# Layer 2 of a graph network kernel: the next step's vector products stand in another place of the step, and the sorting matmuls move 76 columns

## The chip, the cores and the metric

The kernel runs on one core of a Trainium2 chip. The metric is the time of one execution on the device in microseconds (us). The engines named below are PE (TensorE, matmuls; PEld is its loading of weights), DVE (VectorE), ACT (ScalarE), POOL (GpSimd) and SP (SyncE, which here issues DMAs).

## The reference

A graph with 12,500 nodes of 16 features and 412,500 edges goes through two message-passing layers. In each layer an MLP turns the 48 attributes of an edge into a small matrix, that matrix is applied to the features of the edge's sender, and the results are averaged over the edges of each receiver and normalised. Cut to the second layer, which the change touches:

```python
rhat = edge_vec / (norm(edge_vec) + 1e-12);  sh1 = rhat * sqrt(3.0)
w = relu(edge_attr @ w1 + b1) @ w2 + b2
wa = w[:, :256].reshape(E, 16, 16);  wb = w[:, 256:].reshape(E, 4, 16)
s = s0[dst];  v = v0[dst]                       # v: E x 4 x 3
path_a = einsum('ei,eij->ej', s, wa)
path_b = einsum('eic,ec,eij->ej', v, sh1, wb) / sqrt(3.0)
msg = (path_a + path_b) / sqrt(20.0)
node1 = seg_mean(msg, src, N)
return bn_scalar(node1)
```

The product of `v` with `sh1` summed over the three coordinates c, four numbers per edge, is what the text calls the vector products of a step.

## The kernel before

The edges are cut into 403 steps of 1,024 edges (8 tiles of 128). `edge_layer` runs once for each layer; in the path taken here (`by_mail`) each engine has its own program, a `body(s)` called for each step by `every_step`: three steps written out, then a hardware loop that holds two steps, then four written out. Engines meet only through semaphores, and each engine does its instructions in program order, so the order of the calls in `body` is the order of the work.

In a step s of layer 2, PE does: the edge products 0 and 1 (`edge_product`, line 1405), the second sort of step s-2 (`sort_messages(.., 1)`, line 1422), the key product of s+1 (line 1390), the edge products 2 and 3, the hidden product of s+1 (line 1336), `pick_slots` of s+2 (lines 1363 and 1369), and the first sort of s-1. A sort is 20 matmuls, each with a 128x128 one-hot matrix as weights and `SORTED` columns of the message parts moving, five groups of four that accumulate into one PSUM bank. Of the columns, `RC` are read afterwards: 88 in layer 1 and 50 in layer 2.

DVE does in the same step: `choose(s, 0)` and `choose(s, 1)` (line 1672: the edge products in PSUM times the factors of the edge), the rest part of the messages of s-1 (line 1689), `slots` and `place` of s+2 (lines 1642 and 1648: one-hot matrices for `pick_slots`), the low part of s-1 (line 1694), `positions(s-1, 0)` (line 1704: the one-hot matrices of a sort), `join_keys(s, 0)` (line 1680), `choose(s, 2)` and `choose(s, 3)`, `join_keys(s, 1)`. In layer 2 there follow `factors` of s+1 (line 1654) and `edge_vectors` of s+1, which is two instructions: `vector_products` (line 1568, writes `vdot`) and `vector_inputs` (line 1575, a sum over `vdot` into the tile `factor`). The second waits for the semaphore of the first, `vdot_done`, and the first `choose` of the next step waits for that of the second, `vectors_done`:

```python
def choose(s, j):
    if j == 0:
        dve.wait_ge(factors_set, s.n + 1)
        if not first:
            dve.wait_ge(vectors_done, s.n + 1)
    dve.wait_ge(weights_ready, PAIRS * s.n + j + 1)
    after(dve, reduced, 2 * s.n + j // 2 - 1)
```

An edge product j waits until `choose` has read the bank of product j-2 (`weights_used`). A first sort waits for `positions` (`hot_ready`), and each sort for ACT's copy of the sort before it out of `sort_ps` (`boxed`; `fill_box`, lines 1205 and 1206). ACT also copies keys, vectors and slots out of PSUM and does the relu. POOL scatters the boxes to DRAM (line 1088); SP loads attributes, windows, `place_row` and the one-hot rows that layer 1 stored (`hots`). In layer 1, DVE has in the same places `vector_messages` (line 1580) between the first two `choose`, and a second `positions` at the step's end. After the 403 steps of a layer the boxes are read back and summed per receiver (line 1453, `tally`).

Of the kernel before, what the change touches and what calls it, by code (L numbers as in the profile page):

```python
# [95 lines left out]
TAIL = ROOM - LEAST  # L96
F1, F2 = NS + NV * XYZ, NS
RC1, RC2 = 3 * F1 + 4, 3 * F2 + 2
SORTED = 100
HOTS = PAIRS * SLOTS * P  # L100
PER_CHUNK, CHUNKS_IN = 5, 6
BATCH = 5
# [610 lines left out]
def edge_layer(nc, a, dram, keep, total, layer):  # L713

    first = layer == 1
# [6 lines left out]
    SW = ROW if first else COLS2  # L722
    mail = dram["mail1"] if first else dram["mail2"]
    F, RC = (F1, RC1) if first else (F2, RC2)
    PARTS = 3 * F + (1 if first else 0)
    W = F + 1 if first else F
    CW = NEAR if first else NEAR + NV
# [4 lines left out]
    with ExitStack() as ctx:  # L732
# [215 lines left out]
        with nc.Block() as block:  # L948
# [585 lines left out]
            def _(dve):  # L1534
# [29 lines left out]
                def vector_products(s, of, here, count):  # L1564

                    dve.wait_ge(here, count)
                    after(dve, vectors_done, s.n)
                    nc.vector.tensor_tensor(
                        vdot[:], of.rearrange("p t (j c) -> p t j c", c=XYZ),
                        s.cols(unit).unsqueeze(2).to_broadcast([P, TILES, NV, XYZ]),  # L1570
                        ALU.mult).then_inc(vdot_done, 1)

                def vector_inputs(s, to):
                    dve.wait_ge(vdot_done, s.n + 1)
                    nc.vector.reduce_sum(to, vdot[:], AX_X).then_inc(vectors_done, 1)  # L1575
# [10 lines left out]
                def by_mail():  # L1586
# [58 lines left out]
                    def place(s):  # L1645
                        dve.wait_ge(window_in[s.odd], (s.half + 1) * 3 * 16)
                        after(dve, slots_picked, s.n - 1)
                        nc.vector.tensor_scalar(at_place[:, s.odd, :], place_row[:, s.odd, :],
                                                by_part[:, 3:4], None, ALU.is_equal).then_inc(placed, 1)

                    def factors(s):

                        after(dve, weights_used, PAIRS * (s.n - 1))
                        nc.vector.tensor_tensor(
                            factor[:, s.odd, :, 0:NEAR],
                            s.cols(keep["near"]).unsqueeze(2).to_broadcast([P, TILES, NEAR]),
                            ramp[:, 0:NEAR].unsqueeze(1).to_broadcast([P, TILES, NEAR]),
                            ALU.is_equal).then_inc(factors_set, 1)

                    def edge_vectors(s):  # L1660
                        vector_products(s, vectors[:, s.odd, :, :], vectors_ready, s.n + 1)
                        vector_inputs(s, factor[:, s.odd, :, NEAR:CW])

                    def choose(s, j):
# [6 lines that stand above are left out]
                        by_tile = factor[:, s.odd, :, :].rearrange("p (h j) c -> p h j c", h=2)[:, :, j, :]  # L1671
                        nc.vector.tensor_tensor(  # L1672
                            keyed[:, j // 2, :, j % 2, :, :],
                            edge_ps[:, j % 2, :, :].rearrange("p h (o c) -> p h o c", c=CW),
                            by_tile.unsqueeze(2).to_broadcast([P, 2, OUT, CW]), ALU.mult).then_inc(weights_used, 1)
# [32 lines left out]
                    def body(s):  # L1708
                        choose(s, 0)
                        if first and s.has_prev:  # L1710
                            vector_messages(s.prev(), reduced, 2 * s.n, parts)
                        choose(s, 1)
                        if s.has_prev:
                            message_rest_part(s.prev())
                        if s.later(2):
                            slots(s.later(2))
                            if not first:
                                place(s.later(2))
                        if s.has_prev:
                            message_low_part(s.prev())  # L1720
                            positions(s.prev(), 0)
                        join_keys(s, 0)
                        choose(s, 2)
                        choose(s, 3)
                        join_keys(s, 1)
                        if s.has_next:
                            factors(s.next())
                            if not first:
                                edge_vectors(s.next())
                        if first and s.has_prev:  # L1730
                            positions(s.prev(), 1)

# [24 lines left out]
                            place(s)  # L1757
                    factors(Step(0, 0))
                    if not first:
                        edge_vectors(Step(0, 0))  # L1760
                    every_step(dve, body)
                    if first:
                        vector_messages(LAST, reduced, 2 * STEPS, parts)
# [387 lines left out]
```

## Time and profile before

| | |
|---|---|
| median of 3 executions | 8155.0 us (8152.99 to 8168.82) |
| profiled execution: its own time | 8165.01 us |
| its span, first to last instruction | 8163.0 us |
| busy PE / DVE / ACT / POOL | 85% / 89% / 48% / 22% |
| steps of layer 2 | from about 4393 to about 7060 us of the span |
| mean granted TensorE clock | 0.982 of 2.4 GHz |

The span has four stretches that matter: layer 1's steps up to about 3330 us, its tally up to about 4380 us, layer 2's steps, and layer 2's tally. Busy shares over the whole span mix these; the stretch that the change touches has to be read by itself. In the timelines a row merges like instructions that follow one another; the busy time of a row runs to the end of its last instruction, and the next row of the same engine may start before that, since instructions of an engine overlap a little.

### The profile page before, as it was taken

Reading aid. Unit: us, or ns where it says so; the run is one execution under the profiler, and the core shown is the slowest. Engines: PE = TensorE matmul, PEld = TensorE weight load, DVE = VectorE, ACT = ScalarE, POOL = GpSimd, SP = SyncE. Lnnn points to the kernel's source line nnn. Section 1 sums busy time; section 2 is a strip of 40 time slices with the busy share of each in tenths; the row PEclk is TensorE's granted clock in tenths of the full one; section 3 lists DMA queues with packets and bytes.
Section 4 is the critical chain, followed back from the end, with each engine's and each line's share of the span. In section 5 each row is a group of like instructions: output and inputs, shape, how many; then the busy total and the mean of one; then the engine's idle time right before and its main releaser. Section 6 shows DMA issues by size and latency. Waiting matters only on the chain. (4 is left out here: it accounts for less than half of the span.)

```text
span 8163.0 us, 317467 instructions
## 1 busy us (share of the span) xinstructions
PE 6957.1 (85%) x97278; PEld 4415.8 (54%) x97278; DVE 7239.0 (89%) x22202; ACT 3929.2 (48%) x9204; POOL 1773.2 (22%) x2436
## 2 busy tenths in 40 slices
PE   1783888888888888888885999999999999888887
PEld 1311666666666665333333777777777777533332
DVE  7798999999999998787886999999999999887887
ACT  0000444444444445888881333333333333588887
POOL 0000333333333332000001333333333333200000
PEclk9999999999999999999997999999999999999999
DMA  4003555555555554222223666666666666411111
GB/s 169 2 1 138 181 186 186 186 185 181 186 187 186 186 187 159 78 80 78 78 78 115 196 196 196 196 195 196 196 196 196 196 196 196 128 46 45 46 46 43
DMA packets 633610, 1166.14 MB, mean 143 GB/s; under 512 B 312398, under 2 KB 315821, under 8 KB 632394
## 3 DMA queue, kind: packets, MB, share of 16 engines
q1 hardware_dynamic: 568205, 1020.74, 41.1%
q0 software_dynamic: 64480, 142.48, 4.9%
q14 instruction: 165, 1.35, 0.1%
q10 hardware_dynamic: 720, 0.92, 0.0%
q8 instruction: 40, 0.66, 0.0%
HBM read 729.13 MB, written 434.15 MB: 143 GB/s over the span
## 5 line engine op out<-in xcount | busy, mean ns | idle before, releaser
L1088 POOL DMA_INDIRECT mail<-arena,dest_idx x1612 | 1595.8, 990 | 3367.8 <-ACT arena L1206 3334.8
L1453 PE MATMUL weight_ps<-arena 128*85 128x500 bf16 (+1 forms) x7500 | 1865.4, 381 | 251.2 <-ACT arena L1242 160.0
L1746 DVE TENSOR_SCALAR arena<-ramp,number 128x500 bf16<-128x500 f16 x6000 | 1691.4, 347 | 385.2 <-PE weight_ps L1453 294.2
L1422 PE MATMUL sort_ps<-parts,arena 128*128 128x100 bf16 x32240 | 1727.5, 207 | 340.2 <-DVE arena L1704 298.3
L1422 PEld LDWEIGHTS sort_ps<-parts,arena 128*128 128x128 bf16 x32240 | 1537.1, 96 | 508.0 <-issue 474.1
L1704 DVE TENSOR_SCALAR arena<-ramp,pos 128x640 bf16<-128x640 f16 x4836 | 1585.5, 391 | 0.0
L1672 DVE TENSOR_TENSOR arena<-weight_ps,factor 128x240 f32<-128x240 f32 (+1 forms) x3224 | 1322.7, 441 | 215.1 <-DVE factor L1575 186.0
L1453 PEld LDWEIGHTS weight_ps<-arena 128*85 128x85 bf16 (+1 forms) x7500 | 733.9, 112 | 1361.0 <-issue 919.8
L1405 PE MATMUL weight_ps<-arena,hidden 64*128 64x120 f32 (+1 forms) x12896 | 1334.8, 319 | 95.9 <-DVE arena L1672 60.2
L1181 ACT ACTIVATE hidden<-hid_ps,b_sb 128x512 f32<-128x512 f32 x806 | 553.8, 687 | 1783.4 <-PE hid_ps L1336 1783.4
L1205 ACT COPY dest_idx<-dest 128x1 uint32 (+1 forms) x1612 | 308.7, 192 | 1921.7 <-PE sort_ps L1422 1839.9
L1680 DVE TENSOR_REDUCE parts<-arena 128x80 f32<-128x480 f32 (+1 forms) x1612 | 1180.3, 732 | 27.7
L1405 PEld LDWEIGHTS weight_ps<-arena,hidden 64*128 64x128 f32 x12896 | 975.2, 186 | 263.7 <-issue 145.1
L1238 ACT ACTIVATE off_by<-ramp,number 128x500 bf16<-128x500 f16 x1500 | 1050.3, 700 | 119.1 <-DVE number L1739 81.8
L1242 ACT ACTIVATE arena<-off_by 128x500 bf16<-128x500 bf16 x1500 | 929.7, 620 | 88.3 <-PE weight_ps L1453 22.2
L1336 PE MATMUL hid_ps<-attr,w_sb 64*64 64x512 f32 x3224 | 876.0, 620 | 0.0
L1206 ACT CAST arena<-sort_ps 128x440 bf16<-128x440 f32 (+1 forms) x1612 | 708.1, 439 | 0.0
L1390 PE MATMUL key_ps<-slot_nodes,key_w 128*64 128x24 bf16 x29016 | 601.3, 181 | 6.1 <-DMA key_w<-turned_parts 4.1
L1390 PEld LDWEIGHTS key_ps<-slot_nodes,key_w 128*64 128x64 bf16 x29016 | 525.2, 113 | 72.9 <-issue 7.3
L1940 POOL MEMSET ones_n<- 125x128 f32 x2 | 0.4, 206 | 2161.0 <-POOLq L2093 2161.0
L1197 ACT COPY arena<-key_ps 128x480 f32<-128x480 f32 (+1 forms) x806 | 420.2, 521 | 96.7 <-PE key_ps L1390 19.7
L1363 PEld LDWEIGHTS comb_ps<-at_slot,window 128*96 128x96 bf16 x806 | 96.4, 120 | 668.3 <-issue 668.3
(218 smaller groups left out, 4281.6 us busy)
## 6 DMA issues: line engine op xcount, KB each, us to landing
hots<-arena SPq DMA_DIRECT2D x403, 640.0 KB
arena<-hots SPq DMA_DIRECT2D x403, 640.0 KB
attr<-in_attr SPq DMA_DIRECT2D x1612, 96.0 KB
place_row<-place_rows SPq DMA_DIRECT2D x403, 256.0 KB
arena<-mail SPq DMA_DIRECT2D x150, 550.0 KB, 3.6
arena<-mail SPq DMA_DIRECT2D x150, 312.5 KB, 2.9
mail<-arena,dest_idx POOLq DMA_INDIRECT x1612, 3.9
window<-node SPq DMA_DIRECT2D x403, 33.0 KB
```

Of the source, the lines that this page charges most:

```text
L1088: nc.gpsimd.indirect_dma_start(mail[:, :], bass.IndirectOffsetOnAxis(dest_idx[:, 2 * s.odd + c:2 * s.odd + c + 1], 0), box[:, 2 * s.odd + ...
L1238: nc.scalar.activation(off_by[:, m % 2, :], ramp[:, 0:IN_BUCKET], ACT.Square, bias=number[:, k % 2, at:at + 1], scale=-1.0).then_inc(sprea ...
L1242: nc.scalar.activation(spread_hot[:, m % 2, BATCH - 1, :], off_by[:, m % 2, :], ACT.Relu, bias=1.0, scale=-1.0).then_inc(spread_by_act, 1)
L1336: mm = nc.tensor.matmul(hid_ps[lo:lo + HID, :], w1[lo:lo + HID, :], attr[lo:lo + HID, s.odd, :], start=True, stop=True)
L1390: mm = nc.tensor.matmul(key_ps[HID * h:HID * h + HID, o * PAIRS * NEAR:(o + 1) * PAIRS * NEAR], key_w2[:, o, :], slot_nodes[:, s.odd, h * ...
L1405: mm = nc.tensor.matmul(edge_ps[:, j % 2, h, :], hidden[rows_of, s.odd, j * P:(j + 1) * P], node_key[rows_of, s.odd, j, :], start=True, st ...
L1422: mm = nc.tensor.matmul(sort_ps[:, k * SORTED:(k + 1) * SORTED], one_hot[:, c * (1 + s.odd), t, k * P:(k + 1) * P], upper[:, s.odd, c * PA ...
L1453: mm = nc.tensor.matmul(tally_ps[0:PARTS, odd, 0:IN_BUCKET], mail_in[:, k % 3, i * BATCH + j, 0:PARTS], spread_hot[:, m % 2, j, :], start= ...
L1672: nc.vector.tensor_tensor(keyed[:, j // 2, :, j % 2, :, :], edge_ps[:, j % 2, :, :].rearrange("p h (o c) -> p h o c", c=CW), by_tile.unsqu ...
L1680: nc.vector.reduce_sum(parts[:, s.odd, :, 0:OUT].rearrange("p (h g j) o -> p h g j o", h=2, g=2)[:, :, g, :, :], keyed[:, g, :, :, :, :], ...
L1704: ins = nc.vector.tensor_scalar(one_hot[:, c * (1 + s.odd), t, :], ramp[:], s.cols(pos, c * PAIRS + t, 1), None, ALU.is_equal)
L1746: ins = nc.vector.tensor_scalar(spread_hot[:, m % 2, j, :], ramp[:, 0:IN_BUCKET], number[:, k % 2, i * BATCH + j:i * BATCH + j + 1], None, ...
```

## The change

In layer 2, `factors` and the product of the next step's vectors (now `turn_vectors`) stand behind the second `choose` of a step, and the sum over the coordinates (now `sum_vectors`) behind `place`. In layer 1 nothing moves. `SORTED`, the number of columns that a sorting matmul moves, is 100 in layer 1 as before and 76 in layer 2; the tile `parts` shrinks with it.

```diff
-SORTED = 100
@@ edge_layer
     F, RC = (F1, RC1) if first else (F2, RC2)
+    SORTED = 100 if first else 76
@@ by_mail on DVE
-                    def edge_vectors(s):
+                    def turn_vectors(s):
                         vector_products(s, vectors[:, s.odd, :, :], vectors_ready, s.n + 1)
+
+                    def sum_vectors(s):
                         vector_inputs(s, factor[:, s.odd, :, NEAR:CW])
@@ body(s)
                         choose(s, 1)
+                        if not first and s.has_next:
+                            factors(s.next())
+                            turn_vectors(s.next())
                         if s.has_prev:
                             message_rest_part(s.prev())
                         if s.later(2):
                             slots(s.later(2))
                             if not first:
                                 place(s.later(2))
+                        if not first and s.has_next:
+                            sum_vectors(s.next())
                         if s.has_prev:
                             message_low_part(s.prev())
                             positions(s.prev(), 0)
@@
                         choose(s, 3)
                         join_keys(s, 1)
-                        if s.has_next:
+                        if first and s.has_next:
                             factors(s.next())
-                            if not first:
-                                edge_vectors(s.next())
                         if first and s.has_prev:
                             positions(s.prev(), 1)
@@ ahead of the steps
                     if not first:
-                        edge_vectors(Step(0, 0))
+                        turn_vectors(Step(0, 0))
+                        sum_vectors(Step(0, 0))
```

DVE's program of one whole step of layer 2, from its two first `choose` to those of the next step, was this before (the columns are line, instruction, output and inputs; `arena<-weight_ps,factor` is a `choose`, `parts<-arena` a `join_keys`, `arena<-ramp,pos` are the `positions`):

```order
L1672 TENSOR_TENSOR arena<-weight_ps,factor 128x2x160 x2
L1689 TENSOR_TENSOR parts<-parts 128x8x16
L1642 TENSOR_SCALAR at_slot<-slot_row,by_part 128x48
L1648 TENSOR_SCALAR at_place<-place_row,by_part 128x1024
L1694 TENSOR_TENSOR parts<-parts 128x8x16
L1704 TENSOR_SCALAR arena<-ramp,pos 128x640 x4
L1680 TENSOR_REDUCE parts<-arena 128x2x2x16
L1672 TENSOR_TENSOR arena<-weight_ps,factor 128x2x160 x2
L1680 TENSOR_REDUCE parts<-arena 128x2x2x16
L1654 TENSOR_TENSOR factor<-near,ramp 128x8x6
L1568 TENSOR_TENSOR vdot<-vectors,unit 128x96
L1575 TENSOR_REDUCE factor<-vdot 128x8x4
```

The same step of the changed kernel on DVE:

```order
L1674 TENSOR_TENSOR arena<-weight_ps,factor 128x2x160 x2
L1654 TENSOR_TENSOR factor<-near,ramp 128x8x6
L1568 TENSOR_TENSOR vdot<-vectors,unit 128x96
L1691 TENSOR_TENSOR parts<-parts 128x8x16
L1642 TENSOR_SCALAR at_slot<-slot_row,by_part 128x48
L1648 TENSOR_SCALAR at_place<-place_row,by_part 128x1024
L1575 TENSOR_REDUCE factor<-vdot 128x8x4
L1696 TENSOR_TENSOR parts<-parts 128x8x16
L1706 TENSOR_SCALAR arena<-ramp,pos 128x640 x4
L1682 TENSOR_REDUCE parts<-arena 128x2x2x16
L1674 TENSOR_TENSOR arena<-weight_ps,factor 128x2x160 x2
L1682 TENSOR_REDUCE parts<-arena 128x2x2x16
```

The same instructions are there; three of them moved from the end of the step to its front half, and three others now stand between the product into `vdot` and the sum that reads it.

On PE, in the loop of layer 2, the sort rows read like this in the changed kernel, and nothing changes its place:

```order
L1422 MATMUL sort_ps<-parts,arena 128x76 x20
L1390 MATMUL key_ps<-slot_nodes,key_w_2 64x24 x32
```

## Rows read from the trace of the kernel before

**Rows 1.** Busy time by stretch (us, with counts), TensorE clock, DMA share, GB/s
```profile
785.00:3330.00 2545.00, 2205.94 (x40961) 1619.39 (x40958) 2467.03 (x7980) 1131.01 (x2982) 870.36 (x1207) 0.99 0.54 180
...
4500.00:7000.00 2500.00, 2394.77 (x44442) 1788.80 (x44439) 2294.51 (x6458) 919.13 (x3038) 840.32 (x1140) 1.00 0.67 196
```

**Rows 2.** Groups, 4500 to 7000 us: count, busy us, mean ns, idle before
```profile
L1672 DVE TENSOR_TENSOR arena<-weight_ps,factor 128x320 f32<-128x320 f32 x1518 | 668.8, 481 | 179.4 <-DVE factor L1575 179.4
L1680 DVE TENSOR_REDUCE parts<-arena 128x64 f32<-128x640 f32 x760 | 618.2, 813 | 13.1
```

**Rows 3.** DVE timeline of two steps: start us, us, instruction, count, idle before
```profile
5001.95 0.89 DVE L1672 TENSOR_TENSOR arena<-weight_ps,factor 128x320 f32<-128x320 f32 x2 [0.63 <-DVE factor L1575]
5002.76 0.28 DVE L1689 TENSOR_TENSOR parts<-parts 128x128 f32<-128x128 f32 x1
...
5003.74 1.37 DVE L1704 TENSOR_SCALAR arena<-ramp,pos 128x640 bf16<-128x640 f16 x4
5005.03 0.81 DVE L1680 TENSOR_REDUCE parts<-arena 128x64 f32<-128x640 f32 x1
5005.76 0.87 DVE L1672 TENSOR_TENSOR arena<-weight_ps,factor 128x320 f32<-128x320 f32 x2
5006.67 0.82 DVE L1680 TENSOR_REDUCE parts<-arena 128x64 f32<-128x640 f32 x1
5007.40 0.20 DVE L1654 TENSOR_TENSOR factor<-near,ramp 128x48 f32<-128x48 f16 x1
5007.52 0.25 DVE L1568 TENSOR_TENSOR vdot<-vectors,unit 128x96 f32<-128x96 f32 x1
5007.80 0.25 DVE L1575 TENSOR_REDUCE factor<-vdot 128x32 f32<-128x96 f32 x1
5008.37 0.89 DVE L1672 TENSOR_TENSOR arena<-weight_ps,factor 128x320 f32<-128x320 f32 x2 [0.31 <-DVE factor L1575]
...
5015.12 0.49 DVE L1672 TENSOR_TENSOR arena<-weight_ps,factor 128x320 f32<-128x320 f32 x1 [0.64 <-DVE factor L1575]
```

**Rows 4.** PE timeline of the same two steps
```profile
5000.61 1.07 PE L1422 MATMUL sort_ps<-parts,arena 128*128 128x100 bf16 x20
5001.60 0.68 PE L1390 MATMUL key_ps<-slot_nodes,key_w 128*64 128x24 bf16 x32
5002.59 0.94 PE L1405 MATMUL weight_ps<-arena,hidden 64*128 64x160 f32 x8 [0.30 <-DVE arena L1672]
...
5004.53 0.75 PE L1369 MATMUL comb_ps<-window,at_place 128*128 128x12 bf16 x24
5005.35 1.07 PE L1422 MATMUL sort_ps<-parts,arena 128*128 128x100 bf16 x20
5006.38 0.94 PE L1405 MATMUL weight_ps<-arena,hidden 64*128 64x160 f32 x8
5007.25 1.09 PE L1422 MATMUL sort_ps<-parts,arena 128*128 128x100 bf16 x20
...
5013.78 0.39 PE L1422 MATMUL sort_ps<-parts,arena 128*128 128x100 bf16 x5
```

**Rows 5.** Groups of matmuls, 4500 to 7000 us: mean ns of one is last before the bar
```profile
L1422 PE MATMUL sort_ps<-parts,arena 128*128 128x100 bf16 x15186 | 813.7, 207 | 35.9
...
L1369 PE MATMUL comb_ps<-window,at_place 128*128 128x12 bf16 x9120 | 283.8, 168 | 0.0
```

**Rows 6.** Timeline of PEld: the weight loads of one sort
```profile
5005.32 0.95 PEld L1422 LDWEIGHTS sort_ps<-parts,arena 128*128 128x128 bf16 x20
```

**Rows 7.** DVE timeline in layer 1: a product of vectors and what follows it
```profile
1512.41 0.25 DVE L1580 TENSOR_TENSOR parts<-parts,unit 128x96 f32<-128x96 f32 x1
1512.58 0.40 DVE L1672 TENSOR_TENSOR arena<-weight_ps,factor 128x240 f32<-128x240 f32 x1
```

**Rows 8.** SP's waits, 4500 to 7000 us: total, times, longest
```profile
SPq L955 <- PE hid_ps L1336: 767.9, 380, 2.3
```

**Rows 9.** PE timeline near the start of layer 2's steps
```profile
4409.58 1.44 PE L1405 MATMUL weight_ps<-arena,hidden 64*128 64x160 f32 x8
```

**Rows 10.** The stretch around it, with its granted clock
```profile
4405.00:4410.00 5.00, 4.99 (x71) 3.23 (x69) 2.66 (x8) 1.33 (x4) 0.00 (x0) 0.50 0.71 243
```

## The prediction

> **What bounds the kernel now.** I read the busy time by stretch first. The change touches only the 403 steps of layer 2. In the 2,500 us from 4500 to 7000, PE is busy for 2394.77 us (96%) and DVE for 2294.51 us (92%), at a granted clock of 1.00 [rows 1]. Neither is plainly the bound, so the length of a step comes next: `join_keys` runs twice a step and 760 times in that stretch, so 380 steps take 2,500 us, 6.58 us each [rows 2].
>
> Then the timelines of both engines over the same two steps. They are a pair because the loop holds two steps; DVE's pair runs from 5001.95 to 5015.12, which is 13.17 us [rows 3]. In it DVE stands still only ahead of a step's first `choose`: 0.63 or 0.64 us where the loop turns, 0.31 us in its middle, and what it waits for is its own sum into `factor`. Over the stretch that is 179.4 us, all under that one name [rows 2]. Everything else on DVE follows without a gap. PE's pair, from 5000.61 to 5013.78, is also 13.17 us [rows 4]. PE waits once in it, 0.30 us ahead of the edge products 2 and 3, and for a `choose`. So DVE sets the pace: a closed ring of its own work (12.22 us a pair) plus two waits for itself (0.31 and 0.64, together 0.95 us). PE follows 0.30 us a pair behind that limit. The reader should see that both numbers matter: taking away only DVE's wait would gain 0.15 us a step and then meet PE.
>
> **Part 1, DVE's order.** Nothing is added or removed; three instructions move. The first `choose` of a step now comes right behind `join_keys(s, 1)`, and the sum that it depends on was finished half a step earlier. Inside a step the same change of instructions costs nothing: behind `join_keys(s, 0)` at 5005.03 the next `choose` starts 0.73 us later, before the 0.81 us of the join are over [rows 3]. So the waits of 0.95 us a pair go.
>
> The moved instructions also stop waiting for each other. Before, the sum started 0.28 us behind the product and kept DVE for its full 0.25 us [rows 3]. With independent work behind it, a product of the same 128x96 shape in layer 1 holds the next instruction back by only 0.17 us (1512.41 to 1512.58) [rows 7]. I give the sum, of the same 96 inputs, the same 0.17. That saves 0.11 + 0.08 = 0.19 us a step, between nothing and that.
>
> The turn of the loop stays. The wait ahead of `choose` is 0.64 - 0.31 = 0.33 us longer there, which is sequencer work for the branch and registers. Before, it had only the short sum to hide behind; now it has the 0.82 us join. It costs between 0 and 0.33 us a pair; I take 0.1, since the cover is more than twice the price. DVE's pair is then 12.22 - 0.38 + 0.10 = 11.94 us, 5.97 a step. The ends are 5.92 (12.22 - 0.38) and 6.28 (12.22 + 0.33).
>
> What is queued behind the moved work: `rest`, `slots`, `place`, `low` and `positions` come later behind the first `choose` by about 0.46 us (0.12 + 0.17 + 0.17), and PE's first sort waits for `positions`. The vectors that the product reads were copied by ACT a whole step earlier, so the product finds them ready.
>
> **Part 2, 76 columns.** A step has two sorts of 20 matmuls. A group of 20 takes 1.07 us with the last one at 0.207, so they start (1.07 - 0.207) / 19 = 45.4 ns apart [rows 4, 5]. The nearest row with fewer columns and the same 128x128 weights is the 12-column one: (0.75 - 0.168) / 23 = 25.3 ns. On a straight line between them 24 columns are worth 5.5 ns; if the whole spacing went with the columns they would be worth 10.9 ns. I take 10.0: at the granted full level, 2.4 GHz [rows 1], 100 columns at one a clock are 41.7 of the 45.4 ns, so the 100-column row is set by its columns, and the 12-column row (5 ns of columns) plainly by something else. The saving is 40 x 10.0 ns = 0.40 us a step, with 0.22 and 0.44 as ends. PE's pair without its wait is 13.17 - 0.30 = 12.87 us. It becomes 12.87 - 0.80 = 12.07, which is 6.03 a step; the ends are 6.21 and 5.99.
>
> The Trainium skill's page "TensorE: Matmul & The Clock Gate", in its section on the back-to-back issue gap, puts the spacing at the columns over 2.4 GHz plus about 2.5 ns; it would give 44.2 and 34.2 ns, and by it the saving is 0.40 us as well. The same page, in the section on LDWEIGHTS, puts a load of 128 columns at 128/1.2, or 107 ns, and that speaks against this part, for a load that long would leave nothing for fewer moving columns to win. The trace disagrees: the 20 loads of a sort take 0.95 us in all [rows 6].
>
> **Do the two rings fit together?** Let E be the start of a step's edge product 0. The first `choose` can start at about E + 0.6 (half of the 0.94 us, and a hand-over). PE reaches the edge products 2 and 3 at E + 0.87 + 0.80 + 0.69 = E + 2.36 (edge to sort, the shortened sort, and key to edge of rows 4 less the wait). It reaches the first sort 2.76 us later (5002.59 to 5005.35), at E + 5.12, and the next step at about E + 5.95. For a `choose` that starts at T, `positions` starts at T + 0.81 + 0.12 + 0.17 + 0.98 + 0.17 = T + 2.25 and is through at T + 3.62; `choose` 2 starts 1.29 + 0.73 behind that start and is through at T + 4.72 (the spacings of the timeline, with the moved work put in [rows 3]). With a hand-over of 0.19 us (the `choose` of half of 0.89 us from 5001.95, then PE at 5002.59) [rows 3, 4], T must be before E + 1.3 for the sort and before E + 1.03 for the next edge product. There is a room of 0.4 us, so neither ring has to slow the other by more than jitter; I add 0.02. ACT's copy out of `sort_ps` still has the two edge products between the sorts to hide behind. SP waits 2.0 us a step for PE before it loads (767.9 / 380) [rows 8], and the DMA engines go from a share of 0.67 to about 0.73 [rows 1].
>
> **The sum.** The step is PE's 6.03 plus 0.02, 6.05 us. The gain is 6.58 - 6.05 = 0.53 us, times 403 steps 214 us. The profiled execution took 8165 us, 10 more than the median; it would come to 8165 - 214 = 7951, and the median to 8155 - 214 = 7941 us. I write 7943. Layer 1, both tallies and the rest keep their time.
>
> **The rivals.**
>
> A. The columns are worth less. With 5.5 ns each sort matmul, PE needs 6.21 + 0.02 a step, the gain is 0.35 x 403 = 141 us and the time 8014. For it: the two rows alone allow it. Against it: the 41.7 of 45.4 ns.
>
> B. The hand-overs or the loop's turn bite. DVE keeps its 0.28 and 0.25 us around the sum and pays part of the turn: 12.22 + 0.1 a pair is 6.16 a step, gain 0.42 x 403 = 169, time 7986. For it: both engines would be over 97% busy, and no stretch of this trace shows two such engines tied together. Against it: the room above, and layer 1, where DVE is busy for 2467.03 of 2545 us, 97% [rows 1].
>
> C. The gap is not the wait's but a flush that follows whatever reads `vdot` or `factor`, or the wait only changes its name. Then DVE stays at 6.58 and PE's shorter sorts only lengthen its own idle time: no change, 8155. The Trainium skill's "VectorE: DVE Perf Modes", section "The DRAIN you can't avoid", says that semaphores between chained instructions cost nothing extra, since each instruction drains the pipe anyway; by that, moving the sum is worth nothing. Against it: here the same `choose` has no idle time behind a join [rows 3], and 0.31 us behind a sum that it waits for.
>
> D. The other side: PE's clock falls to its lower level (1.2 GHz) in layer 2. The sorts move a quarter fewer columns. At the lower level, 0.50 [rows 10], the two edge products took 1.44 us [rows 9] where they take 0.94 at the full one [rows 4]. With that factor of 1.53 on all of PE's work a step takes 6.03 x 1.53 = 9.2 us, 3.2 more than 6.05. It decides from 214 / (403 x 3.2) = 17% of the steps on; with a quarter of them the time would be 7941 + 322 = 8263. For it: PE moves fewer columns in each sort. Against it: PE keeps fewer waits than before, and layer 1 is granted 0.99 with PE busy only 2205.94 of 2545 us [rows 1].
>
> **How the numbers follow.** The forecast has 0.70, A 0.10, B 0.13, C 0.03, D 0.04. The lower end takes both rings at their low ends, 5.99 a step less jitter: 0.60 x 403 = 242, so 7913; I go to 7905. The upper end reaches past B and most of A, to 8010. Only C and D and the edge of A lie above. A measurement tells about 0.2% (16 us) from no change, so faster has 0.70 + 0.10 + 0.13 = 0.93, same 0.03, slower 0.04.
>
> **What the profile after would show.** The idle time of `choose` named for `factor` is gone. Sorts take about 0.86 us for 20 (19 x 35.4 + 0.2), and their start-to-start falls from 0.99 to 0.80. The stretch of layer 2's steps is about 2,440 us instead of 2,650, with PE at 97% or more and DVE at 97%. PE's waits for `choose` turn into DVE's waits for an edge product, `weight_ps`, of about 0.05 us a step. The clock stays 1.00. I am wrong if the sorts still take 1.0 us, if idle time turns up on DVE under another name with 0.2 us or more a step, or if the clock in that stretch is below 0.98.

## The result, and the profile after

The changed kernel takes 7884.16 us (median of 4, 7881.99 to 7886.57), the kernel before 8158.8 us (median of 4). The ratio is 0.9662, with a 95% interval of 0.9645 to 0.9679: 3.4% faster, 275 us. The forecast was 7943 us with a range from 7905 to 8010. The sign was right, and so was the first half of the mechanism: DVE's waits for its own sum went away. The second half was not: the forecast had PE set the pace afterwards, and DVE still does. The measured time lies 21 us below the low end of the range.

First the stretch of layer 2's steps by busy time, in the kernel after (columns as in [rows 1]; the layer ends earlier, so the window is 4500 to 6500):

```profile
4500.00:6500.00 2000.00, 1935.46 (x39778) 1441.19 (x39776) 1976.93 (x5778) 823.88 (x2720) 736.35 (x1020) 1.00 0.75 219
```

DVE is busy for 99% of it, PE for 97%. The stretches that the change does not touch kept their content: 785 to 3330 us has DVE busy for 2466.82 us, against 2467.03 [rows 1]. The groups of the same window (columns as in [rows 2]) give the length of a step and the waits left:

```profile
L1674 DVE TENSOR_TENSOR arena<-weight_ps,factor 128x320 f32<-128x320 f32 x1360 | 596.9, 479 | 11.4
L1682 DVE TENSOR_REDUCE parts<-arena 128x64 f32<-128x640 f32 x680 | 552.9, 813 | 11.7
...
L1405 PE MATMUL weight_ps<-arena,hidden 64*128 64x160 f32 x5438 | 596.5, 332 | 57.9 <-DVE arena L1674 57.9
```

680 `join_keys` are 340 steps in 2,000 us: 5.88 us a step, where it was 6.58 [rows 2]. The 0.70 us times 403 steps are 282 us, and the span fell by 280 (8163.0 to 7882.8). The wait of `choose` for `factor`, 179.4 us before [rows 2], is gone and no named wait of DVE took its place; what waits is PE, for `choose`, 57.9 us in the 340 steps. The forecast had it the other way round, DVE waiting for an edge product.

DVE's timeline of one step and the start of the next (columns as in [rows 3]):

```profile
5003.01 0.82 DVE L1682 TENSOR_REDUCE parts<-arena 128x64 f32<-128x640 f32 x1
5003.75 0.88 DVE L1674 TENSOR_TENSOR arena<-weight_ps,factor 128x320 f32<-128x320 f32 x2
...
5004.66 0.25 DVE L1568 TENSOR_TENSOR vdot<-vectors,unit 128x96 f32<-128x96 f32 x1
5004.83 0.28 DVE L1691 TENSOR_TENSOR parts<-parts 128x128 f32<-128x128 f32 x1
...
5005.57 0.24 DVE L1575 TENSOR_REDUCE factor<-vdot 128x32 f32<-128x96 f32 x1
5005.73 0.27 DVE L1696 TENSOR_TENSOR parts<-parts 128x128 f32<-128x128 f32 x1
5005.93 1.33 DVE L1706 TENSOR_SCALAR arena<-ramp,pos 128x640 bf16<-128x640 f16 x4
5007.18 0.81 DVE L1682 TENSOR_REDUCE parts<-arena 128x64 f32<-128x640 f32 x1
5007.91 0.88 DVE L1674 TENSOR_TENSOR arena<-weight_ps,factor 128x320 f32<-128x320 f32 x2
5008.81 0.82 DVE L1682 TENSOR_REDUCE parts<-arena 128x64 f32<-128x640 f32 x1
5009.70 0.89 DVE L1674 TENSOR_TENSOR arena<-weight_ps,factor 128x320 f32<-128x320 f32 x2
```

The reader should see three things. The product holds its follower back by 0.17 us and the sum by 0.16. Behind a join that ends a step, the next `choose` comes 0.74 us later in the middle of the loop (5003.01 to 5003.75) and 0.89 us later at its turn (5008.81 to 5009.70), so the turn costs 0.15 us a pair. And `positions` take 1.33 us, where they took 1.37 [rows 3] and, in the other step of the pair before, 1.43:

```profile
5010.11 1.43 DVE L1704 TENSOR_SCALAR arena<-ramp,pos 128x640 bf16<-128x640 f16 x4
```

PE's timeline of the same time (columns as in [rows 4]):

```profile
5002.72 0.94 PE L1405 MATMUL weight_ps<-arena,hidden 64*128 64x160 f32 x8 [0.16 <-DVE arena L1674]
5003.60 0.87 PE L1422 MATMUL sort_ps<-parts,arena 128*128 128x76 bf16 x20
5004.40 0.68 PE L1390 MATMUL key_ps<-slot_nodes,key_w 128*64 128x24 bf16 x32
5005.00 0.81 PE L1405 MATMUL weight_ps<-arena,hidden 64*128 64x160 f32 x8
5005.75 1.08 PE L1336 MATMUL hid_ps<-attr,w_sb 64*64 64x512 f32 x4
...
5007.50 0.85 PE L1422 MATMUL sort_ps<-parts,arena 128*128 128x76 bf16 x20
5008.53 0.94 PE L1405 MATMUL weight_ps<-arena,hidden 64*128 64x160 f32 x8 [0.17 <-DVE arena L1674]
```

Here stands what the prediction missed. The edge products 2 and 3 now take 0.81 us, and the hidden product starts 0.75 us behind their start; before, the same eight records took 0.94 us from 5002.59 [rows 4], with 0.87 us to the hidden product:

```profile
5003.46 1.08 PE L1336 MATMUL hid_ps<-attr,w_sb 64*64 64x512 f32 x4
```

The key product is followed after 0.60 us, before after 0.99 with a marked wait of 0.30 [rows 4], which leaves 0.69. PE's groups before were stretched by waits that no row marks: between the two edge products of one group PE also waits for a `choose`, and a merged row hides that in its duration. The run with the order alone, below, shows where the rest was.

### The profile page after: what moved, and what is told of

Read it like the earlier page. It is cut to its first block and busy times, and to the rows that moved or that the text cites. A ratio compares the mean times of both kernels' runs of the same rounds, so it can differ in the third digit from the quotient of the medians.

```text
span 7882.8 us, 317467 instructions
## 1 busy us (share of the span) xinstructions
PE 6708.0 (85%) x97278; PEld 4225.1 (54%) x97278; DVE 7148.4 (91%) x22202; ACT 3930.7 (50%) x9204; POOL 1758.1 (22%) x2436
## 3 DMA queue, kind: packets, MB, share of 16 engines
q14 instruction: 165, 1.35, 0.1%
## 5 line engine op out<-in xcount | busy, mean ns | idle before, releaser
L1422 PE MATMUL sort_ps<-parts,arena 128*128 128x100 bf16 (+1 forms) x32240 | 1556.7, 202 | 314.8 <-DVE arena L1706 302.2
L1422 PEld LDWEIGHTS sort_ps<-parts,arena 128*128 128x128 bf16 x32240 | 1383.1, 97 | 469.5 <-issue 454.7
L1706 DVE TENSOR_SCALAR arena<-ramp,pos 128x640 bf16<-128x640 f16 x4836 | 1557.7, 384 | 0.0
L1405 PE MATMUL weight_ps<-arena,hidden 64*128 64x120 f32 (+1 forms) x12896 | 1284.2, 314 | 92.0 <-DVE arena L1674 68.8
L1405 PEld LDWEIGHTS weight_ps<-arena,hidden 64*128 64x128 f32 x12896 | 939.0, 187 | 225.4 <-issue 180.6
```

Source lines behind the costliest of these rows:

```text
L1405: mm = nc.tensor.matmul(edge_ps[:, j % 2, h, :], hidden[rows_of, s.odd, j * P:(j + 1) * P], node_key[rows_of, s.odd, j, :], start=True, st ...
L1422: mm = nc.tensor.matmul(sort_ps[:, k * SORTED:(k + 1) * SORTED], one_hot[:, c * (1 + s.odd), t, k * P:(k + 1) * P], upper[:, s.odd, c * PA ...
L1706: ins = nc.vector.tensor_scalar(one_hot[:, c * (1 + s.odd), t, :], ramp[:], s.cols(pos, c * PAIRS + t, 1), None, ALU.is_equal)
```

## The experiments

Two theories stood against each other. **N**: DVE alone set the pace, before and after, and the forecast had counted too much as PE's own need. **O**, the prediction's: PE needs 6.43 us a step with 100 columns and 6.03 with 76. Ratios below are against the kernel before, run on the same chip. Differences from the changed kernel compare medians from different chips, on which the kernel before lay between 8158.8 and 8163.1 us, so a few us of them mean nothing.

**The order alone, 100 columns.**

```diff
-    SORTED = 100 if first else 76
+    SORTED = 100
```

> The new order of DVE with 100 columns in both layers. Theory N (DVE alone set the pace before, and PE's groups were stretched by hidden waits for it): PE needs about 5.5 us a step with 76 columns and 5.9 with 100, DVE 5.88, so a step takes about 5.93 us and the time is 7905 us (7890 to 7940). Theory O (the prediction's: PE's pair without its wait is 12.87 us, 6.43 a step with 100 columns): 7884 + 0.55 x 403 = 8106 us.

Measured: 7884.11 us, ratio 0.9660 (0.9647 to 0.9673), the same as the whole change. That is 6 us below N's range, whose step of 5.93 us was 0.05 too long, and it refutes O by 222 us. In the window of 4500 to 6500 us both engines are at their limit:

```profile
4500.00:6500.00 2000.00, 1995.54 (x39778) 1525.43 (x39780) 1976.91 (x5779) 823.14 (x2720) 760.85 (x1020) 1.00 0.76 219
```

DVE's 1976.91 us are those of the changed kernel, 1976.93; PE went from 1935.46 to 1995.54 and that cost nothing. The 76 columns bring nothing in the new order.

One step of the loop's pair runs on PE here without any wait, with 100 columns:

```profile
5007.57 1.06 PE L1422 MATMUL sort_ps<-parts,arena 128*128 128x100 bf16 x20
5008.56 0.81 PE L1405 MATMUL weight_ps<-arena,hidden 64*128 64x160 f32 x8
5009.40 1.07 PE L1422 MATMUL sort_ps<-parts,arena 128*128 128x100 bf16 x20
5010.40 0.68 PE L1390 MATMUL key_ps<-slot_nodes,key_w 128*64 128x24 bf16 x32
5011.01 0.81 PE L1405 MATMUL weight_ps<-arena,hidden 64*128 64x160 f32 x8
5011.75 1.08 PE L1336 MATMUL hid_ps<-attr,w_sb 64*64 64x512 f32 x4
...
5013.43 0.25 PE L1422 MATMUL sort_ps<-parts,arena 128*128 128x100 bf16 x2
```

It takes 5.86 us. Two of them are 11.72, where PE's pair before took 13.17 [rows 4]. So 1.45 us of that pair were waiting, and a row marked 0.30 of them. The largest unmarked piece, 0.21 us a step, is not inside a merged row: from the hidden product to the first sort PE needs 1.68 us here and took 1.89 before (5003.46 to 5005.35). That sort started 0.24 us behind the end of `positions` (5003.74 + 1.37) [rows 3, 4], about the hand-over of 0.25 us of the run with the sum at the step's end, where such a wait is marked: the gap had been a wait for `positions`, which the view did not name.

**The columns alone, the old order.**

```diff
-SORTED = 100
+    SORTED = 100 if first else 76
```

> The old order of DVE with 76 columns in layer 2. Theories N and O both have DVE's ring of 6.58 us as the bound here, so no change: 8159 us (8140 to 8170), and more idle time on PE. A rival, that the columns themselves bring a good part of the 275 us, has 8060 us or less.

Measured: 8119.77 us, ratio 0.9952 (0.9939 to 0.9966). Both theories missed: 40 us of 8160 are gained, though no instruction of DVE moved. DVE's timeline of the two kinds of step shows where:

```profile
5002.19 0.89 DVE L1672 TENSOR_TENSOR arena<-weight_ps,factor 128x320 f32<-128x320 f32 x2 [0.63 <-DVE factor L1575]
...
5003.94 1.26 DVE L1704 TENSOR_SCALAR arena<-ramp,pos 128x640 bf16<-128x640 f16 x4
...
5008.46 0.89 DVE L1672 TENSOR_TENSOR arena<-weight_ps,factor 128x320 f32<-128x320 f32 x2 [0.31 <-DVE factor L1575]
...
5010.21 1.37 DVE L1704 TENSOR_SCALAR arena<-ramp,pos 128x640 bf16<-128x640 f16 x4
```

The waits are as before. `positions` take 1.26 and 1.37 us, where they took 1.37 and 1.43: 0.17 us a pair, 0.085 x 403 = 34 us. `place` (line 1648) gives most of the rest, about 0.05 us a pair. So something else stretches these instructions of DVE, and the columns moved it. The candidate is POOL, with the scatter of a box (line 1088) and the copy of the next step's numbers (line 1083) right behind it. Beside the `positions` of 1.26 us:

```profile
5003.18 0.96 POOL L1088 DMA_INDIRECT mail<-arena,dest_idx  x1 [1.05 <-ACT arena L1206]
5004.14 0.23 POOL L1083 CAST parts<-idx 128x16 f32 x1
```

**50 columns in the new order.**

```diff
-    SORTED = 100 if first else 76
+    SORTED = 100 if first else 50
```

> The changed kernel with 50 columns in layer 2, which is all that is read of a sort. Theory N: DVE's ring of 5.88 us stays, 7884 us within 16, with PE busy for about 0.4 us a step less. Theory O, PE still sets the pace: 26 columns x 40 at 2.4 GHz are 0.43 us a step, about 7710 us. If the clock goes by how much PE moves, the granted clock falls below 0.95 in layer 2 and the time rises above 7950.

Measured: 7924.97 us, ratio 0.9714 (0.9701 to 0.9727): 41 us slower than with 76, where N had said 7884 within 16, O 7710, and the clock's theory above 7950. PE is busy for 1796.25 of the 2,000 us, and the granted clock stays at 1.00. `positions` explain it. DVE's row, and the row of the scatter on POOL that lies over it:

```profile
5009.40 1.43 DVE L1706 TENSOR_SCALAR arena<-ramp,pos 128x640 bf16<-128x640 f16 x4
```

```profile
5009.15 0.96 POOL L1088 DMA_INDIRECT mail<-arena,dest_idx  x1 [0.86 <-ACT arena L1206]
```

In the changed kernel the scatter starts 0.07 us ahead of `positions` (at 5005.93):

```profile
5005.86 0.98 POOL L1088 DMA_INDIRECT mail<-arena,dest_idx  x1 [0.84 <-ACT arena L1206]
```

With 50 columns it starts 0.25 us ahead (5009.15 and 5009.40): it waits for ACT's copy of a sort, and the sorts end earlier against DVE. In the old order with 76 columns, the step with 1.26 us has a scatter that ends at 5004.14, 0.20 us behind the start of `positions`.

**The sum directly behind the product.**

```diff
                             turn_vectors(s.next())
+                            sum_vectors(s.next())
...
-                        if not first and s.has_next:
-                            sum_vectors(s.next())
```

> The changed kernel with the sum directly behind the product, so that it waits for it but nothing waits for the sum soon. Theory N: the sum starts 0.28 us behind the product instead of letting the next start after 0.17, 0.11 us a step, 7884 + 44 = 7928 us (7915 to 7945). By the rival that a wait between chained instructions costs nothing: 7884 us.

Measured: 7933.31 us, ratio 0.9728 (0.9714 to 0.9741). Against 7884 that is 49 us, 0.12 us a step. N holds: the short wait between two neighbours has a price. The sum starts 0.29 us behind the product, where the changed kernel's next instruction starts after 0.17:

```profile
5005.09 0.25 DVE L1568 TENSOR_TENSOR vdot<-vectors,unit 128x96 f32<-128x96 f32 x1
5005.38 0.25 DVE L1575 TENSOR_REDUCE factor<-vdot 128x32 f32<-128x96 f32 x1
```

**The sum at the end of the step.**

```diff
-                        if not first and s.has_next:
-                            sum_vectors(s.next())
                         if s.has_prev:
                             message_low_part(s.prev())
...
+                        if not first and s.has_next:
+                            sum_vectors(s.next())
                         if first and s.has_next:
                             factors(s.next())
```

> The changed kernel with factors and the product behind the second choose, but the sum at the end of the step, where it was before; so only the wait of choose for the sum is back. Theory N (DVE's ring of its own work and waits for itself sets the pace): 0.31 and 0.64 us of idle time return in a pair, the sum costs its 0.25 instead of 0.16 us twice, and the 0.15 us at the loop's turn is inside the 0.64: 0.98 us a pair, 7884 + 0.49 x 403 = 8081 us (8050 to 8110). A rival, that the long wait was for the product and the sum together and half of it goes with the product's early place: about 7990.

Measured: 8035.25 us, ratio 0.9846 (0.9831 to 0.9861), 151 us more than the changed kernel; N had said 197 with a range from 8050 up, and its rival 7990, so both missed. DVE's timeline shows both waits back, the one at the loop's turn shorter than before:

```profile
5003.30 0.89 DVE L1674 TENSOR_TENSOR arena<-weight_ps,factor 128x320 f32<-128x320 f32 x2 [0.44 <-DVE factor L1575]
...
5009.51 0.89 DVE L1674 TENSOR_TENSOR arena<-weight_ps,factor 128x320 f32<-128x320 f32 x2 [0.31 <-DVE factor L1575]
```

0.31 and 0.44 us of idle time a pair are 0.375 us a step, and times 403 that is the 151.

What the 0.31 us are can be read from DVE's sequencer instructions, which the timelines leave out. These stand between the end of the sum (5008.05) and the `choose` at 5008.37 in the kernel before (line, instruction, count, shortest/median/longest ns, first and last start in us):

```profile
L1668 DVEq EVENT_SEMAPHORE  x1: 21/21/21, 5008.1 to 5008.1; - x1
L1669 DVEq FUSED_REGOPS  x1: 53/53/53, 5008.2 to 5008.2; - x1
L117 DVEq FUSED_REGOPS  x1: 53/53/53, 5008.3 to 5008.3; - x1
```

The first is the wait for `vectors_done`, which stands as an instruction by itself. The other two belong to the next two waits of `choose`; they start 0.07 and 0.17 us behind the first, and `choose` 0.10 behind the last. A sum or a join, whose wait for the instruction in front is part of the instruction itself, starts 0.03 to 0.04 us behind that one's end (5007.52 + 0.25 and 5007.80, 5005.76 + 0.87 and 5006.67) [rows 3]. So the wait as such costs little; what costs is what the sequencer has still to do behind it. That is read from the trace; no run takes these two instructions away.

Where the loop turns, the branch (line 920) has to be done as well. Before the change it began with the sum, and from there to `choose` the sequencer took 0.87 us (5001.08 to 5001.95), of which the sum covered 0.24. In the changed kernel the same chain begins with the join and takes 0.87 us too (5008.83 to 5009.70); an instruction could have followed the join after 0.74, and the rest is the 0.15 us seen above. In the run with the sum at the step's end the branch is over before the sum starts (5002.31 and 5002.62), and the 0.13 us that the turn still adds (0.44 less 0.31) lie behind the wait's own instruction, where the next comes 0.19 us later instead of 0.07. Why it does is open.

**PE's own need.** Two kernels shorten DVE's ring by leaving out two of the four instructions of `positions` in the loop of layer 2, so that half of the one-hot matrices of a first sort are stale. One has 76 columns and one, with `SORTED = 100` in both layers, has 100:

```diff
-                        for t in range(PAIRS):
+                        for t in range(PAIRS if first or isinstance(s.n, int) else 2):
```

> The changed kernel, 76 columns, with two of the four instructions of positions left out in the loop of layer 2 (half of the one-hot matrices of a step's first sort are stale), which shortens DVE's ring by about 0.63 us to 5.25 us and lets PE's own need show. Theory N: PE needs 5.47 us (the unstalled spacings 0.79 + 0.61 + 0.75 + 1.68 + 0.80 + 0.84), so 7884 - 0.38 x 398 = 7733 us (7710 to 7780). Theory O, the prediction's PE term of 6.03 us: no gain at all, 7884.

> The same with 100 columns in both layers. Theory N: PE needs 5.87 us with 100 columns (1.01 + 0.61 + 0.74 + 1.68 + 0.99 + 0.84 in the trace of the new order with 100 columns), so almost nothing is gained over 7884: 7870 to 7890. Against the run with 76 columns, 40 matmuls at 10 ns show as 0.4 us a step, 160 us. If the columns are worth 5.5 ns, the two differ by 88 us.

Measured: 7734.95 us (ratio 0.9477, 0.9463 to 0.9492) with 76 columns and 7871.09 us (0.9648, 0.9633 to 0.9663) with 100. N gave 7733 and 7870 to 7890. So PE can run a step in about 5.5 us with 76 columns and 5.86 with 100, where the prediction had 6.03 and 6.43. With 100 columns the wait has changed sides, which is how a bound on PE looks in the list of waits:

```profile
DVE arena L1674 <- PE weight_ps L1405: 169.8, 341, 0.5
```

The difference of 136 us is 8.4 ns for each of the 16,120 sorting matmuls (403 x 40), which are 24 columns narrower; with 76 columns DVE is still busy for 1936.64 of 2,000 us, so this is a lower bound, and the spacing in the groups says 10.5: (0.86 - 0.197) / 19 is 34.9 ns, against 45.4.

**The scatter later.** This tests what stretches `positions`: the scatter of the second box, and the number copy behind it, wait until they are over.

```diff
                         if s.has_prev and s.prev().has_prev:
+                            if not first:
+                                after(pool, hot_ready, s.n)
                             send_box(s.prev().prev(), 1)
```

> The changed kernel, where POOL in layer 2 waits for the end of positions before it starts the scatter of the second box of s-2. Theory P: one of the four instructions of positions is stretched by 0.07 us (0.11 to 0.17 in the kernel before, with the scatter at another place under it) because POOL's scatter runs beside it; without the overlap positions takes 1.26 instead of 1.33 us, and as DVE sets the pace, the time falls by 0.07 x 403 = 28 us to 7856. Rival: the stretch comes from something else, a transfer or PE, and nothing changes: 7884. If the later scatter delays the boxes, slower than 7884.

Measured: 7861.29 us (7849.77 to 7862.12), ratio 0.9630 (0.9617 to 0.9644), 23 us less than the changed kernel, whose four executions all lie above 7881. DVE's row and POOL's:

```profile
5002.88 1.27 DVE L1708 TENSOR_SCALAR arena<-ramp,pos 128x640 bf16<-128x640 f16 x4
```

```profile
5005.04 0.96 POOL L1088 DMA_INDIRECT mail<-arena,dest_idx  x1 [3.08 <-DVE arena L1708]
```

The same edit with 50 columns in layer 2:

> 50 columns in layer 2 together with the late scatter. 50 columns alone cost 40 us against 76, and the trace shows positions at 1.42 to 1.43 us instead of 1.33, with POOL's scatter 0.25 us earlier under it. Theory P (the scatter beside positions stretches it, and the columns only move the scatter): 7858 us within 10, the same as the late scatter with 76 columns, positions at 1.26 us. Rival (50 columns are slower in themselves, by waits of PE): 7900.

Measured: 7854.89 us, ratio 0.9626 (0.9613 to 0.9639). This is the sharper test: 50 columns alone are 41 us slower than 76, and with the scatter out of the way they are not slower at all, with PE's waits for `choose` (119.6 us in the window, against 58.5) doing no harm. POOL's work over `positions` is the cause; 50 columns only moved it.

Both runs moved the number copy together with the scatter. Two other traces tell them apart. In the old order with 76 columns the copy ran wholly beside `positions` (5004.14 to 5004.37), and they took 1.26 us. And in the kernel with 76 columns and two instructions of `positions`, the two are stretched where only a scatter is beside them, the copy coming at 5006.16:

```profile
5005.14 0.78 DVE L1706 TENSOR_SCALAR arena<-ramp,pos 128x640 bf16<-128x640 f16 x2
...
5010.55 0.68 DVE L1706 TENSOR_SCALAR arena<-ramp,pos 128x640 bf16<-128x640 f16 x2
```

```profile
5005.20 0.96 POOL L1088 DMA_INDIRECT mail<-arena,dest_idx  x1 [0.57 <-issue]
...
5010.80 0.96 POOL L1088 DMA_INDIRECT mail<-arena,dest_idx  x1 [0.81 <-ACT arena L1206]
```

So it is the scatter. The second pair of rows shows that running beside it is not enough: a scatter that starts 0.25 us behind `positions` stretches nothing, one that starts 0.06 behind costs 0.10 us. Which part of a scatter does it is open.

**A kernel that beats both.** As DVE is the bound, its work is what to move. The product of the vectors goes to POOL, two steps ahead.

```diff
                         set_numbers(s)
+                        if not first and s.later(2):
+                            pool_turn(s.later(2))
                         if s.has_prev:
                             send_box(s.prev(), 0)
+
+                    def pool_turn(s):
+                        pool.wait_ge(vectors_ready, s.n + 1)
+                        after(pool, vectors_done, s.n)
+                        nc.gpsimd.tensor_tensor(
+                            vdot[:], vectors[:, s.odd, :, :].rearrange("p t (j c) -> p t j c", c=XYZ),
+                            s.cols(unit).unsqueeze(2).to_broadcast([P, TILES, NV, XYZ]),
+                            ALU.mult).then_inc(vdot_done, 1)
...
-                            turn_vectors(s.next())
```

> The changed kernel with the product of the vectors moved from DVE to POOL (two steps ahead, between the number copy and the second scatter). Theory N: DVE still sets the pace and is 0.17 us a step shorter, 5.88 - 0.17 = 5.71 us, above the 5.47 us that PE needs; 7884 - 68 = 7816 us. It is less if POOL's product runs beside positions or place and stretches them. If PE set the pace: 7884.

Measured: 7789.99 us, ratio 0.9546 (0.9533 to 0.9559), 94 us below the changed kernel and 373 below the one before. The expected 68 us are the product's 0.17 us a step. The rest, 26 us, is again the loop's turn. DVE's timeline across it:

```profile
5003.95 0.82 DVE L1694 TENSOR_REDUCE parts<-arena 128x64 f32<-128x640 f32 x1
5004.71 0.89 DVE L1686 TENSOR_TENSOR arena<-weight_ps,factor 128x320 f32<-128x320 f32 x2
```

0.76 us instead of 0.89, a gain of 0.13 a pair. The product takes 0.37 us on POOL, where DVE needed 0.25.

The late scatter and the product on POOL together:

> Late scatter and the product on POOL together. Theory N and P: DVE is at 5.83 - 0.17 = 5.66 us a step, PE needs 5.47; 7858 - 68 = 7790 us (7780 to 7815). If POOL's chain of wait, scatter, copy, product and scatter becomes too long for a step (0.98 + 0.2 + 0.3 + 0.98 plus its waits, against 5.66), the boxes come free late and the time stays above 7850.

Measured: 7794.36 us, ratio 0.9547 (0.9534 to 0.9560). The expected 7790 was nearly met, but by two errors that cancel: the product alone had gained 94 us and not 68, and the late scatter adds nothing to it. `positions` are short again, 378 ns an instruction instead of 397, which is 27 us in the window. Against that stand waits of DVE of 24 us in the window that the product alone did not have, the largest of them

```profile
DVE at_slot L1656 <- DMA place_row<-place_rows: 11.7, 22, 1.2
```

and 11 us by which `slots` and `place` became longer.

## Why the prediction went wrong, step by step

- **DVE sets the pace by waits for itself.** Right for the kernel before. The idle time of 0.95 us a pair disappeared with the order alone, and with the sum put back at the step's end 0.31 and 0.44 us returned.
- **A neighbour's wait costs 0.11 us.** Right: 0.12 us a step in the run with the sum behind the product.
- **DVE's ring, 5.97 us.** Measured 5.88. The turn cost 0.15 us a pair where I took 0.10; against that, `positions` shrank from spacings of 1.29 and 1.35 us to 1.25 and `place` and the sum by a little. That term was not in the sum at all: the scatter moved against `positions`. It is about 0.07 us a step, 28 us. The 0.10 for the turn was taken as a part of 0.33; the trace shows a chain of 0.87 us that the join covers for 0.74.
- **PE's pair, 12.87 us less 0.80, 6.03 a step.** This is the step that failed, and it set the forecast, because the sum took the larger of the two rings. The saving by the columns was sized well (10.0 ns against 10.5 by the spacing, at least 8.4 by the times). The 12.87 was not PE's own need. I took from PE's pair only the idle time that a row marked, 0.30 us, where 1.45 us of it were waiting: ahead of the first sorts, inside the groups of edge products and behind the key product. PE needs 5.86 us with 100 columns and about 5.5 with 76. The sentence that DVE's order alone would gain 0.15 us a step and then meet PE fell with it: the order alone gained 276 us, 0.68 a step. With PE's need right, the prediction's own method gives DVE's 5.97 us: a gain of 0.61 x 403 = 246 us, 7909. That is still 25 us too slow, about the size of the missing term of `positions`.
- **The range.** Its low end was PE's low end, 5.99 us a step. With DVE's low end of 5.92 it would have been 7889, still above the measured 7884. (6.58 - 5.99 is 0.59 and not 0.60; nothing hangs on it.)
- **The loads of weights.** That the trace disagrees with the length of a load was misread. Here is the row for the sorts, 4500 to 7000 us, in the kernel before:

```profile
L1422 PEld LDWEIGHTS sort_ps<-parts,arena 128*128 128x128 bf16 x15187 | 714.7, 96 | 133.1 <-issue 100.2
```

One load takes 96 ns, near the 107 ns of the Trainium skill's "TensorE: Matmul & The Clock Gate", section on LDWEIGHTS. But 20 of them take 0.95 us, so they start 45 ns apart and overlap one another, and narrower matmuls had something to win. The same page's section on the back-to-back issue gap gives the formula that the prediction used, and gives it for an isolated matmul; here, in a stream of loads and matmuls, the spacing was 45.4 and 34.9 ns where the formula has 44.2 and 34.2.

- **The two rings fit together.** Right; no time is lost between them. But it is PE that has time to spare.
- **The rivals.** A and B looked for a smaller gain, and no rival had a larger one, though an overcounted need of PE is an error of that sign. C, by which a wait between chained instructions is free, is refuted by two runs, 49 and 151 us. The Trainium skill's "VectorE: DVE Perf Modes", section "The DRAIN you can't avoid", has a semaphore between chained instructions free. The trace agrees as far as a wait that is part of the instruction starts it 0.03 to 0.04 us behind its producer's end. But an instruction that need not wait starts before that end (0.17 us behind the start of a product of 0.25), and a wait with sequencer instructions behind it came 0.31 us late, so the measurement decides against carrying the rule over to this kernel. D did not occur: the clock is 1.00 in the stretch even with 50 columns.
- **What the 76 columns did.** Nothing in the new order (7884.1 against 7884.2 us), where I had given them 0.38 of the 0.53 us a step. In the old order they bring 40 us; the timelines put that down to the scatter's place, and no run with the old order and a late scatter tests it.

## What to carry to other kernels

The busy or waiting time that a row marks on a second engine is not its need: where its groups are released piece by piece by the first engine, waits lie inside the merged rows and in short gaps between them. Its need is the sum of the shortest spacing seen for each group, in a stretch where nothing holds it, or a run in which the first engine is made shorter. An instruction with a chain of waits ahead of it should not need the result of a short instruction just in front: there the sequencer's work behind the wait is bare, and at a loop's turn more of it. Here half a step of distance hid all of it but 0.15 us a pair. Neighbours of which the second carries its one wait itself lose little.

When two changes come together, run each alone. Here one was worth all of the gain and the other nothing, and the trace of both together does not tell that.

## What the runs showed of the hardware that was not expected

A scatter issued by POOL can stretch DVE's `positions` when it runs beside them, depending on where in the scatter they fall. In the changed kernel one of the four instructions takes 0.45 us instead of 0.38, before the change one took 0.48 or 0.54, and with 50 columns two take about 0.46. The group takes 1.26 us without a scatter beside it and up to 1.43 with it. When DVE is the bound, that makes 23 us here (7884 to 7861), and 70 us with 50 columns (7925 to 7855). The Trainium skill's "GPSIMD Engine Reference", in its section on the specifications, says that POOL shares its SBUF interfaces with VectorE; the runs agree that the two disturb each other, and do not show through which path.

A wait that is part of a DVE instruction costs it 0.03 to 0.04 us behind its producer's end. The first `choose` of a step, which has two more sequencer instructions behind the wait, came 0.31 us behind the end of the sum. Where the loop turns it came 0.64 us behind, and 0.44 with `factors` and the product moved away; the sequencer took 0.87 us from the branch to this `choose`, and 0.75 in the kernel with the product on POOL. What this costs is the part of the chain that the instruction in front does not cover.
